# All five order tables of a decoder-layer kernel laid out anew, with the same operations

## The chip, the cores and the metric

One Trainium2 chip, 8 cores in two dies of four. Every core runs the same program on its own two of the 16 batch entries, with all the weights, and the cores exchange nothing. The metric is the device time in microseconds (us) of the slowest core.

## What is computed

One decoder layer over x of 16 x 256 x 512, in float32, with three sublayers, each followed by a layer norm without weights:

```python
x = layernorm(x + differential_attention(x))   # 16 heads, two softmaxes a head over 256 keys,
                                               # p1 v - lambda p2 v, RMS norm over a head, times Wo
x = layernorm(x + cross_attention(x, ctx))     # 16 heads over the 256 channels; 512 positions
x = layernorm(x + silu(x Wu) * (x Wg) Wd)      # 512 -> 2048 -> 512, weights rounded to -1, 0, 1 times
                                               # the mean of |W| of the whole matrix
```

The ternary rounding needs the mean absolute value of each 512 x 2048 matrix before the first rounded weight can be used.

## The kernel before

**Staging.** There are four phases: (batch 0, stage 1), (1, 1), (0, 2), (1, 2); stage 1 is the self-attention and stage 2 the cross-attention. The feed-forward part of batch 0 is woven into the last phase, that of batch 1 ends the kernel. Each engine runs a list of named steps in exactly the order that its own table in `ORDER_TEXT` gives ("pe" TensorE, "act" ScalarE, "dve" VectorE, "pool" GpSimd, "sp" the DMA queue of SyncE). A name has a kind, the batch, often the stage, and a number: `A:0.2.5` is maxima item 5 of batch 0, stage 2; `S:1.1.6.0-1` stands for two steps. An engine never takes a step out of turn: whatever waits at the head of a list holds up all that stands behind it on that engine. Semaphore waits are worked out from the tables (class `Signal`: a step waits for the count at which the step it depends on has passed), and so are the PSUM banks (`banks()`), so another order gives other wait counts and other banks with no other edit.

**The attention steps.** `QKP`/`QK`/`QKL` make Q and K (product on PE, high half on ACT, low half on DVE; every matrix is kept as two float16 halves). `OPS:b.st.i.w` are three DMAs on SP that place half i of Q (w=0) or K (w=1) in the operands `q_op` and `k_op`. `A` is a score product on PE (L686 or L691) into a ring of three PSUM banks, whose row maxima DVE takes (L1181, L1184). When the items of a group are done, `T` turns the maxima (PE L699, DVE L1191) and SP puts them into a row of `q_op` (L577). `S` then makes the scores with the maximum taken off (PE L710, L716), `S` on ACT the exponentials (L948), `SUB` on POOL the low half of the probabilities in stage 1 (L1018), `AV` on PE the product with V (L748, L736), `AVE` on ACT clears its one bank (L964). The first `S` on PE of a group waits for the DMA of its `T`. There are 5 groups in the first phase and 4 in each other; the first S of group g in stage 2 is `S:b.2.8g.0`.

**After a stage.** `R1`, `R1M`, `R1B` (DVE, two instructions each, L1199 to L1221; POOL L1044 to L1051) are division, difference and RMS norm of a quarter of the heads, `ATP` and `OPP` transposition and output product, `LN1`, `LN1S`, `LN1N` (L1244 to L1253) the layer norm, `X1` and `X1L` its halves, `Q2P`, `K2P`, `V2P` the products of stage 2. Stage 2 has `R2`, `XTP`, `OTP`, `OP2P`, `LN2*` and `FTP` in their place, and `UGP` (L799) and `DN` (L816) are the feed-forward products.

**Weights.** `LWX` and `LWO` (SP) load 1 MB each, for cross-attention and for Wo; `W:6` and `W:5` (ACT L846 and L848, then POOL) split them. `W:6` ends with an exponential (L852) that waits for `LAM` on DVE (L1095, L1096). `XC` loads the context, `LOADX` the residual. `WD:0-47` load the feed-forward weights in 512 KB pieces into four stages, the first 24 for `WA` (ACT L864, absolute sums), the last 24 for `WR` and `WQ` (ACT L875, L882). `WD:n` waits until its stage is free.

## Time and profile before

| | |
|---|---|
| time, median of 2 runs | 349.9 us (348.31 to 351.5) |
| the profiled execution | 351.69 us, span of its slowest core 349.9 us |
| spans of the 8 cores | 343.5 to 349.9 us |
| granted TensorE clock | 0.981 to 0.992 |
| busy: PE, DVE, ACT, POOL | 90%, 72%, 71%, 35% of the span |
| matmuls | 2496 |

The profiled execution took 1.8 us more than its longest span, and 1.8 us more than the median of the runs. All views are of core 4, the slowest, where no other is named.

### The profile page before, as it was taken

The page shows a single profiled execution, that of the slowest core. Times are in us where ns is not written, and L with a number is a line of the kernel's source. Part 1 is how long each engine was busy: PE and PEld are TensorE (multiplying, and loading weights), DVE is VectorE, ACT ScalarE, POOL GpSimd, SP SyncE. Part 2 cuts the span into 40 slices and gives each one's busy share as a digit, 9 for nine tenths or more (in the row PEclk, how much of TensorE's full clock was granted, in tenths as well). Part 3 has the DMA queues.
Part 4 walks back from the last instruction along what each step waited for, and adds up shares of the span by engine and source line. Part 5 has one row for each costly group of instructions (what it writes and reads, how often), then busy time and mean ns, then how long its engine had stood idle before and what let it go on. Part 6 is the DMA issues. An engine that isn't in the chain of part 4 may idle for free.

```text
span 349.9 us, 6600 instructions; the slowest of 8 cores (343.5 to 349.9 us)
## 1 busy us (share of the span) xinstructions
PE 314.5 (90%) x2496; PEld 183.8 (53%) x2496; DVE 250.2 (72%) x480; ACT 248.7 (71%) x435; POOL 121.9 (35%) x91
## 2 busy tenths in 40 slices
PE   0896799799998767899999999999999999999993
PEld 0672488566555444333433433475556744788641
DVE  1565978979988699988877999966621757184823
ACT  3469499679998487999877999968778891144300
POOL 8924797994969497410300000000000001000000
PEclk9999899999999899999999999999999999999998
DMA  7997365867886612622260055500024100000101
GB/s 194 295 299 177 120 242 146 273 213 221 248 281 179 184 44 61 211 81 101 67 207 0 3 149 184 179 3 0 2 60 122 60 3 0 3 0 2 59 3 60
DMA packets 17905, 41.42 MB, mean 118 GB/s; under 512 B 2897, under 2 KB 9042, under 8 KB 17490
## 3 DMA queue, kind: packets, MB, share of 16 engines
q1 hardware_dynamic: 17296, 40.97, 38.3%
q8 instruction: 20, 0.33, 0.4%
q10 hardware_dynamic: 578, 0.04, 0.1%
q14 instruction: 11, 0.09, 0.1%
HBM read 33.59 MB, written 1.05 MB: 99 GB/s over the span
## 4 chain that ended last, share of the span: by engine, by line
PE 64%; DVE 13%; DMA 9%; ACT 8%; issue 4%; POOL 1%; SPq 1%; POOLq 0%; ACTq 0%; DVEq 0%
PE ps_f L598 8%; PE ps_v L736 8%; PE ps_s L716 7%; PE ps_s L799 7%; PE ps_a L691 7%; PE ps_a L799 6%; PE ps_a L816 4%; DVE mcol L1184 4%; DMA hid<-in_ctx_in 4%; PE ps_f L799 4%; ACT area_prob L948 3%; ACT area_act L864 3%; DVE mcol L1181 2%; DMA area_ops<-qk_l 2%; PE ps_v L748 2%
## 5 line engine op out<-in xcount | busy, mean ns | idle before, releaser
L948 ACT ACTIVATE area_prob<-ps_s 128x512 f32<-128x512 f32 x192 | 104.1, 618 | 16.9 <-PE ps_s L716 11.8
L1184 DVE TENSOR_REDUCE mcol<-ps_a 128x1 f32<-128x512 f32 x128 | 80.9, 683 | 10.5 <-PE ps_a L691 10.4
L1018 POOL TENSOR_TENSOR area_prob<-area_prob 128x1024 f16<-128x1024 f32 x32 | 60.9, 1924 | 13.9 <-ACT area_prob L948 13.9
L1056 POOL TENSOR_TENSOR rstd<-var,small 128x1 f32<-128x1 f32 x8 | 5.4, 677 | 134.0 <-DVE var L1088 134.0
L691 PE MATMUL ps_a<-area_ops 127*128 127x512 f16 x128 | 42.7, 386 | 5.9 <-DVE mcol L1184 3.6
L1181 DVE TENSOR_REDUCE mcol<-ps_a 128x2 f32<-128x512 f32 x64 | 40.4, 681 | 6.2 <-PE ps_a L686 6.0
L716 PE MATMUL ps_s<-area_ops 128*128 128x512 f16 x128 | 42.0, 381 | 1.2 <-ACT area_prob L948 0.5
L691 PEld LDWEIGHTS ps_a<-area_ops 127*128 127x128 f16 x128 | 12.0, 98 | 29.3 <-DVE mcol L1184 18.7
L686 PE MATMUL ps_a<-area_ops 127*128 127x256 f16 x128 | 22.2, 281 | 5.8 <-DVE mcol L1181 4.1
L875 ACT ACTIVATE area_act<-area_act,small 128x1024 f32<-128x1024 f32 x24 | 27.2, 1181 | 0.0
L882 ACT ACTIVATE w<-area_act,round_col 128x1024 fp8e4<-128x1024 f32 x24 | 26.9, 1174 | 0.0
L864 ACT ACTIVATE area_act<-area_act 128x1024 f32<-128x1024 f32 x24 | 25.5, 1075 | 0.0
L964 ACT ACTIVATE sums<-ps_v 128x260 f32<-128x260 f32 (+1 forms) x40 | 17.6, 440 | 9.0 <-PE ps_v L748 8.5
L799 PE MATMUL ps_s<-fx_h,w 128*128 128x256 f16 x104 | 23.5, 272 | 0.0
L799 PE MATMUL ps_s<-fx_l,w 128*128 128x256 f16 x104 | 23.5, 272 | 0.0
L710 PE MATMUL ps_s<-area_ops 128*128 128x256 f16 x128 | 21.9, 290 | 1.8 <-ACT area_prob L948 1.1
L716 PEld LDWEIGHTS ps_s<-area_ops 128*128 128x128 f16 x128 | 12.1, 97 | 20.3 <-ACT area_prob L948 13.3
L748 PE MATMUL ps_v<-values,area_prob 128*128 128x65 f16 x512 | 20.9, 194 | 2.1 <-ACT sums L964 1.4
L748 PEld LDWEIGHTS ps_v<-values,area_prob 128*128 128x128 bf16 (+1 forms) x512 | 18.9, 98 | 5.3 <-ACT sums L964 2.4
L799 PE MATMUL ps_a<-fx_l,w 128*128 128x256 f16 x96 | 21.6, 272 | 0.0
L799 PE MATMUL ps_a<-fx_h,w 128*128 128x256 f16 x96 | 21.6, 272 | 0.0
L1061 POOL TENSOR_TENSOR rstd<-var,small 128x1 f32<-128x1 f32 x4 | 2.4, 598 | 51.1 <-DVE var L1088 51.1
(219 smaller groups left out, 692.3 us busy)
## 6 DMA issues: line engine op xcount, KB each, us to landing
area_act<-in_w_ffn SPq DMA_DIRECT2D x48, 512.0 KB, 4.6
area_ops<-qk_h SPq DMA_DIRECT2D x32, 128.0 KB, 2.6
area_prob<-in_wa SPq DMA_DIRECT2D x4, 512.0 KB, 10.2
area_ops<-qk_l SPq DMA_DIRECT2D x16, 128.0 KB, 2.5
hid<-in_xT SPq DMA_DIRECT2D x2, 512.0 KB, 6.1
area_prob<-in_wa SPq DMA_DIRECT2D x1, 1024.0 KB, 14.0
area_act<-in_wx SPq DMA_DIRECT2D x1, 1024.0 KB, 16.7
hid<-in_ctx_in SPq DMA_DIRECT2D x2, 512.0 KB, 10.3
```

What stands on the lines that cost most here:

```text
L598: last = pe.matmul(dst, a, c, start=k == 0 and j == 0, stop=k == n - 1 and j == 2)
L691: last = pe.matmul(bank_a(s), q_op[0:ROWS_A, i * P:(i + 1) * P], k_op[0:ROWS_A, h * D:(h + 1) * D], start=True, stop=True)
L716: last = pe.matmul(bank(s), k_op[0:ROWS_B, h * D + kb * P:h * D + kb * P + P], q_op[0:ROWS_B, h * D:(h + 1) * D], start=True, stop=True)
L736: last = pe.matmul(ps_v[32 * j:32 * j + 32, :], v2[b][:, kb * HEADS + 4 * g + j, :], prob32[(turn(s) - 1 + j // 2) % N32][:, j % 2 * BANK: ...
L748: last = pe.matmul(ps_v[:, r * 65:(r + 1) * 65], part[:, col:col + P], v1[b][:, kb * HEADS + c, :], start=start, stop=True, skip_group_che ...
L799: last = pe.matmul(bank(s)[:, w * T:(w + 1) * T], w8[:, w, k * E + e * P:k * E + e * P + P], half[:, k * T:(k + 1) * T], start=k == 0 and ...
L864: act.activation(w_stage[i % STAGES], w_stage[i % STAGES], ACT.Abs, accum_out=part_sums[:, i // W_PIECES, i % W_PIECES:i % W_PIECES + 1])\
L875: act.activation(w_stage[n % STAGES], w_stage[n % STAGES], ACT.Copy, scale=inv_sc[:, w:w + 1], bias=ROUND)\
L948: act.activation(prob32[t % N32][:, half * BANK:(half + 1) * BANK], bank(s), ACT.Exp, scale=SCALE)\
L1018: pool.tensor_tensor(prob_lo[t % NPL], prob32[t % N32], prob_hi[t % N32], ALU.subtract)\
L1181: dve.tensor_reduce(mcol[:, g, 2 * n:2 * n + 2], bank_a(s).rearrange("p (t k) -> p t k", t=TB), AX.X, ALU.max).then_inc(a_free.sem, 1)
L1184: dve.tensor_reduce(mcol[:, g, n:n + 1], bank_a(s), AX.X, ALU.max).then_inc(a_free.sem, 1)
```

## The change

Only the five texts of `ORDER_TEXT` change. Every table has the same steps as before, each once, in another order; waits and bank numbers follow from that. The tables were laid by a search against a model of the kernel which now also has stretches of TensorE at half rate, instructions of DVE and POOL that wait for each other, and six sets of load times. None of that is in the kernel, which has the order alone. The parts that the prediction speaks of:

```diff
     "pe": """
-        QKP:0.0.0-1 QKP:0.1.0-1 QKP:0.2.0-1 QKP:0.3.0-1 BT VVP:0.0.0 VVP:0.1.0 VVP:0.0.1 VVP:0.1.1 A:0.1.0-7 A:0.1.12
...
-        QKP:1.2.0-1 A:0.1.31 AV:0.1.6 S:0.1.9.1 S:0.1.10.0-1 T:0.1.4 A:1.1.0 S:0.1.11.0 A:1.1.1 AV:0.1.7 QKP:1.3.0
-        A:1.1.2-3 S:0.1.11.1 S:0.1.12.0-1 QKP:1.3.1 S:0.1.13.0-1 A:1.1.4-5 AV:0.1.8 A:1.1.6-7 S:0.1.14.0-1 AV:0.1.9
...
-        A:1.1.27-28 AV:1.1.3 T:1.1.2 OPP:0.0 S:1.1.6.1 S:1.1.7.0-1 OPP:0.1 A:1.1.29 AV:1.1.4 A:1.1.30-31 V2P:0.1
-        AV:1.1.5 S:1.1.8.0-1 Q2P:0.0 AV:1.1.6-7 T:1.1.3 Q2P:0.1 AV:1.1.8 A:0.2.0 S:1.1.9.0-1 WSP S:1.1.10.0-1 A:0.2.1
...
-        A:0.2.29-31 OPP:1.1 S:0.2.7.0-1 T:0.2.1 AV:0.2.3 AV:0.2.5 AV:0.2.7 A:0.2.32 S:0.2.8.0-1 S:0.2.9.0 A:0.2.33-34
...
-        A:1.2.60-62 UGP:0.5.1 AV:1.2.15 A:1.2.63 S:1.2.19.0-1 UGP:0.6.0-1 S:1.2.20.0-1 UGP:0.7.0-1 S:1.2.21.0 T:1.2.3
-        S:1.2.21.1 AV:1.2.17 AV:1.2.19 S:1.2.22.0-1 UGP:0.8.0 S:1.2.23.0-1 UGP:0.8.1 S:1.2.24.0-1 UGP:0.9.0
...
+        QKP:0.0.0-1 BT QKP:0.1.0-1 QKP:0.2.0-1 QKP:0.3.0-1 VVP:0.0.0 VVP:0.1.0 A:0.1.0 VVP:0.0.1 VVP:0.1.1
...
+        S:0.1.10.0 A:0.1.31 S:0.1.10.1 AV:0.1.6 QKP:1.2.1 AV:0.1.7 T:0.1.4 A:1.1.0 S:0.1.11.0-1 A:1.1.1
+        QKP:1.3.0-1 S:0.1.12.0 AV:0.1.8 A:1.1.8 S:0.1.12.1 A:1.1.2 AV:0.1.9 VVP:1.0.0 S:0.1.13.0 A:1.1.3-5
...
+        A:1.1.28 AV:1.1.4 T:1.1.2 S:1.1.6.1 OPP:0.1 S:1.1.7.0-1 S:1.1.8.0 AV:1.1.5 V2P:0.1 A:1.1.29-30 AV:1.1.6
+        S:1.1.8.1 A:1.1.31 S:1.1.9.0-1 Q2P:0.0 T:1.1.3 AV:1.1.7 Q2P:0.1 S:1.1.10.0-1 S:1.1.11.0 AV:1.1.8
...
+        T:0.2.0 AV:1.1.13 A:0.2.19-20 AV:1.1.14-15 S:0.2.0.0-1 A:0.2.21 S:0.2.1.0-1 ATP:1.0 A:0.2.22 S:0.2.2.0-1
...
+        OPP:1.0 A:0.2.29-31 S:0.2.6.1 OPP:1.1 S:0.2.7.0-1 T:0.2.1 A:0.2.32 AV:0.2.5 AV:0.2.7 A:0.2.33
+        S:0.2.8.0-1 S:0.2.9.0 A:0.2.34 S:0.2.9.1 A:0.2.35-36 S:0.2.10.0 Q2P:1.0 A:0.2.48 S:0.2.10.1 S:0.2.11.0
...
+        A:0.2.45 V2P:1.0 A:0.2.46 A:0.2.52 A:0.2.47 S:0.2.15.1 V2P:1.1 T:0.2.2 A:0.2.53-55 K2P:1.0 A:0.2.56-57
+        S:0.2.16.0-1 S:0.2.17.0 A:0.2.58-59 AV:0.2.13 AV:0.2.15 S:0.2.17.1 A:0.2.60 S:0.2.18.0-1 A:0.2.61-62
...
+        A:1.2.45-46 UGP:0.0.1 S:1.2.14.1 A:1.2.47 S:1.2.15.0 XTP:1.0 S:1.2.15.1 A:1.2.53-54 T:1.2.2 AV:1.2.11
+        AV:1.2.13 AV:1.2.15 A:1.2.55 S:1.2.16.0-1 A:1.2.56 UGP:0.1.0 A:1.2.57 S:1.2.17.0 UGP:0.1.1 UGP:0.2.0
...
+        AV:1.2.19 AV:1.2.21 T:1.2.3 S:1.2.22.1 S:1.2.23.0 UGP:0.7.0 S:1.2.23.1 UGP:0.7.1 S:1.2.24.0 UGP:0.8.0
...
     "act": """
-        W:0 XS:0 W:1-4 QK:0.0-2 CS:0 BS QK:0.3 W:5 VV:0.0-1 W:6 S:0.1.0.0-1 S:0.1.1.0 XS:1 S:0.1.1.1 S:0.1.2.0
...
-        S:1.1.5.0-1 WA:19 S:1.1.6.0 WA:20-21 S:1.1.6.1 S:1.1.7.0-1 AVE:1.1.4 WA:22 X1:0.0-1 V2:0.1 S:1.1.8.0 AVE:1.1.5
...
+        W:0 XS:0 W:1-3 BS QK:0.0-1 W:4 QK:0.2 CS:0 QK:0.3 W:5 VV:0.0-1 W:6 S:0.1.0.0-1 XS:1 S:0.1.1.0-1
...
+        S:1.1.6.0 WA:20 S:1.1.6.1 AVE:1.1.5 S:1.1.7.0-1 X1:0.0 V2:0.1 X1:0.1 S:1.1.8.0-1 S:1.1.9.0 WA:21
...
     "dve": """
-        W:0 XSL:0 W:1-4 QKL:0.0-3 BS A:0.1.0-7 T:0.1.0 A:0.1.12 T:0.1.1 VVL:0.0-1 A:0.1.13-14 LAM A:0.1.8 A:0.1.15
...
-        A:0.1.28-31 QKL:1.2 T:0.1.4 A:1.1.0-1 R1:0.1 R1M:0.1 R1B:0.1 A:1.1.2-6 QKL:1.3 A:1.1.7-8 T:1.1.0 A:1.1.9-10
...
-        Q2L:0.1 A:0.2.0 WSC A:0.2.1-8 R1B:1.1 A:0.2.9-19 T:0.2.0 R1:1.2 R1M:1.2 R1B:1.2 R1:1.3 R1M:1.3 R1B:1.3
...
+        W:0 XSL:0 W:1-3 QKL:0.0 BS QKL:0.1 W:4 QKL:0.2-3 A:0.1.0 VVL:0.0 A:0.1.1 A:0.1.4-6 A:0.1.2-3 A:0.1.7
+        T:0.1.0 A:0.1.12 VVL:0.1 T:0.1.1 A:0.1.13-14 A:0.1.8 A:0.1.15 LAM A:0.1.9-11 A:0.1.16 T:0.1.2 A:0.1.24
...
+        T:0.1.4 A:1.1.0 R1:0.1 R1M:0.1 R1B:0.1 QKL:1.3 A:1.1.1 A:1.1.8 A:1.1.2-7 VVL:1.0 T:1.1.0 A:1.1.9-12
...
+        A:1.1.29-31 T:1.1.3 Q2L:0.0 R1:1.1 R1M:1.1 WSP R1B:1.1 Q2L:0.1 A:0.2.0 WSC A:0.2.1-5 A:0.2.16 A:0.2.6-15
+        A:0.2.17-19 T:0.2.0 R1:1.2 R1M:1.2 R1B:1.2 R1:1.3 R1M:1.3 R1B:1.3 A:0.2.20-22 ATL:1.0 A:0.2.23-25
...
     "sp": """
-        XT:0 LWX XC:0 LWO OPS:0.1.0.1 OPS:0.1.0.0 OPS:0.1.1.1 XT:1 OPS:0.1.1.0 T:0.1.0-1 WD:0-1 T:0.1.2 LOADX:0 WD:2-4
...
+        XT:0 XC:0 LWO OPS:0.1.0.1 OPS:0.1.0.0 LWX OPS:0.1.1.1 OPS:0.1.1.0 XT:1 T:0.1.0-1 WD:0-1 T:0.1.2 WD:2-5
```

## Rows read from the trace of the kernel before

**Rows 1.** Spans and granted clocks of the cores.

```profile
core 4: 349.9 us, clock 0.986
...
core 7: 349.0 us, clock 0.990
```

**Rows 2.** Busy time by stretch, core 4: from:to, length, busy by engine, clock, DMA.

```profile
9.90:40.00 30.10, 25.82 (x157) 16.52 (x157) 18.66 (x28) 17.93 (x21) 17.58 (x11) 0.94 0.75 218
40.00:110.00 70.00, 64.20 (x746) 47.08 (x746) 61.60 (x111) 62.17 (x131) 58.94 (x40) 1.00 0.76 239
110.00:150.00 40.00, 31.01 (x280) 16.31 (x280) 34.73 (x65) 30.85 (x55) 26.98 (x21) 0.96 0.38 112
150.00:281.00 131.00, 130.56 (x878) 63.83 (x878) 95.75 (x189) 113.65 (x193) 5.68 (x6) 1.00 0.26 81
```

**Rows 3.** Chain of waits, 21 to 31 us: start, us, what.

```profile
25.16 4.38 DMA area_ops<-qk_l
```

**Rows 4.** Instructions of ACT in order of time, core 4, 31 to 40 us.

```profile
39.58 0.20 ACT L852 ACTIVATE small<-small 128x2 f32<-128x2 f32 x1 [4.44 <-DVE small L1096]
```

**Rows 5.** The same of ACT and PE on core 7, 55 to 61 us.

```profile
55.97 1.06 ACT L864 ACTIVATE area_act<-area_act 128x1024 f32<-128x1024 f32 x1 [1.62 <-DMA area_act<-in_w_ffn]
...
60.28 0.66 PE L748 MATMUL ps_v<-values,area_prob 128*128 128x65 f16 x16 [1.22 <-ACT sums L964]
```

**Rows 6.** DVE, POOL and PE around 66 us, core 4.

```profile
65.71 2.19 DVE L1211 SCALAR_TENSOR_TENSOR area_act<-area_act,small 128x256 f32<-128x256 f32 x1
...
65.72 1.89 POOL L1018 TENSOR_TENSOR area_prob<-area_prob 128x1024 f16<-128x1024 f32 x1
...
69.76 0.39 PE L686 MATMUL ps_a<-area_ops 127*128 127x256 f16 x2 [1.88 <-DVE mcol L1181]
```

**Rows 7.** ACT, the first step behind X1:0.1 of batch 0, core 4.

```profile
109.47 0.58 ACT L915 ACTIVATE wa_h<-ps_f 128x512 f32<-128x512 f32 x1
```

**Rows 8.** Chain of waits, core 4, 114 to 136 us.

```profile
114.14 4.04 DMA area_ops<-qk_l
...
126.33 1.93 DVE squares L1217
...
128.71 6.58 DVE mcol L1184 x11
```

**Rows 9.** DVE and PE where the maxima of stage 2 begin, core 4.

```profile
118.94 0.69 DVE L1184 TENSOR_REDUCE mcol<-ps_a 128x1 f32<-128x512 f32 x1 [1.58 <-PE ps_a L691]
...
129.36 0.39 PE L691 MATMUL ps_a<-area_ops 127*128 127x512 f16 x1 [2.58 <-DVE mcol L1184]
```

**Rows 10.** DVE on core 7, the same two instructions.

```profile
127.10 0.53 DVE L1217 TENSOR_TENSOR squares<-area_act 128x256 f32<-128x256 f32 x1
127.67 0.42 DVE L1221 TENSOR_REDUCE msq<-squares 128x8 f32<-128x256 f32 x1
```

**Rows 11.** PE from the first T to its scores, core 4.

```profile
34.42 0.27 PE L699 MATMUL ps_a<-ident,mcol 128*8 128x128 f32 x1 [0.20 <-DVE mcol L1181]
...
37.11 0.80 PE L710 MATMUL ps_s<-area_ops 128*128 128x256 f16 x3 [0.69 <-DMA area_ops<-mrow]
```

**Rows 12.** PE from T:0.2.1 to its scores, core 5.

```profile
150.43 0.27 PE L699 MATMUL ps_a<-ident,mcol 128*16 128x128 f32 x1
...
154.45 0.81 PE L716 MATMUL ps_s<-area_ops 128*128 128x512 f16 x3 [0.72 <-DMA area_ops<-mrow]
```

**Rows 13.** Chain of waits, core 4: the same T, and one UGP pair.

```profile
153.17 0.43 PE ps_s L716 x2
153.60 0.11 PE ps_a L699
153.71 2.71 PE ps_v L736 x24
...
156.88 0.81 PE ps_s L716 x3
...
228.39 1.77 PE ps_f L799 x16
```

More of the change, by code:

```diff
@@ new lines @@
+        QKP:1.3.0-1 S:0.1.12.0 AV:0.1.8 A:1.1.8 S:0.1.12.1 A:1.1.2 AV:0.1.9 VVP:1.0.0 S:0.1.13.0 A:1.1.3-5
+        VVP:1.0.1 A:1.1.6 S:0.1.13.1 A:1.1.7 S:0.1.14.0 AV:0.1.10 A:1.1.9 T:1.1.0 A:1.1.10 S:0.1.14.1 S:0.1.15.0
+        AV:0.1.11 A:1.1.11 S:0.1.15.1 A:1.1.12 ATP:0.0 A:1.1.13 AV:0.1.12 A:1.1.14-15 AV:0.1.13 S:1.1.0.0-1
+        VVP:1.1.0-1 AV:0.1.14 S:1.1.1.0-1 S:1.1.2.0 T:1.1.1 A:1.1.16-17 K2P:0.0 S:1.1.2.1 AV:0.1.15 S:1.1.3.0
+        AV:1.1.0 K2P:0.1 A:1.1.18 A:1.1.24 AV:1.1.1 A:1.1.19 S:1.1.3.1 S:1.1.4.0 V2P:0.0 A:1.1.20 S:1.1.4.1
@@ new lines @@
+        R1:0.2 ATL:0.0 A:1.1.13 R1M:0.2 A:1.1.14-15 VVL:1.1 T:1.1.1 A:1.1.16-17 R1B:0.2 K2L:0.0 R1:0.3 R1M:0.3
+        R1B:0.3 K2L:0.1 A:1.1.18 A:1.1.24 A:1.1.19-20 A:1.1.25 A:1.1.21-22 A:1.1.26 ATL:0.1 A:1.1.23 R1:1.0
+        R1M:1.0 LN1:0.0 A:1.1.27 T:1.1.2 LN1S:0.0 R1B:1.0 LN1:0.1 LN1S:0.1 LN1N:0.0 A:1.1.28 LN1N:0.1 X1L:0.0-1
+        A:1.1.29-31 T:1.1.3 Q2L:0.0 R1:1.1 R1M:1.1 WSP R1B:1.1 Q2L:0.1 A:0.2.0 WSC A:0.2.1-5 A:0.2.16 A:0.2.6-15
+        A:0.2.17-19 T:0.2.0 R1:1.2 R1M:1.2 R1B:1.2 R1:1.3 R1M:1.3 R1B:1.3 A:0.2.20-22 ATL:1.0 A:0.2.23-25
@@ L168 @@
[L168 to L169 removed]
+        CSL:0 W:5-6 SUB:0.1.0 XSL:1 SUB:0.1.1-9 R1B:0.0 R1N:0.0 SUB:0.1.10 R1B:0.1 SUB:0.1.11-12 R1N:0.1
+        SUB:0.1.13-15 SUB:1.1.0-1 R1B:0.2 SUB:1.1.2 R1N:0.2 R1B:0.3 R1N:0.3 SUB:1.1.3-5 LN1S:0.0 SUB:1.1.6
+        LN1S:0.1 R1B:1.0 SUB:1.1.7-8 VONES:0 SUB:1.1.9-13 R1N:1.0 SUB:1.1.14-15 R1B:1.1 R1N:1.1 R1B:1.2 R1N:1.2
@@ L170 @@
+        R1B:1.3 R1N:1.3 LN1S:1.0-1 CSL:1 VONES:1 LN2S:0.0-1 LN2S:1.0-1 FV:0.0-1 FV:1.0-1
     """,
     "sp": """
[L172 to L175 removed]
```

158 lines of the change are left out of this document (77 added, 81 removed).

## The prediction, made before the changed kernel was run

> **What bounds the kernel now.** I read the spans of the cores first, then the busy times by stretch, then the chain of waits, and at each gap of TensorE (PE) the instructions in order of time. The reader is to see three things. First, the metric is the slowest core, and two cores stand within 1 us of each other with different losses: core 4 at 349.9 us, core 7 at 349.0 [rows 1]. A gain on one of them alone moves the time by at most 0.9. Second, from 150 to 281 us PE is busy 130.6 of 131 us at the full clock [rows 2]; what follows is the feed-forward product, also on PE. There an order can only lose. The idle time lies before: 4.3 us of 30.1 from 9.9 to 40, 5.8 of 70 from 40 to 110, and 9.0 of 40 from 110 to 150, 19.1 together [rows 2]. Third, in those stretches DVE is nearly as full as PE (61.6 of 70 and 34.7 of 40), so PE idles mostly because an item's maxima are late.
>
> What each step costs on PE: 0.22 us for one A or S of stage 2 (two take 0.43), 0.90 for an AV (24 matmuls in three steps take 2.71), 0.11 for a T, 0.89 for a UGP (16 matmuls in two take 1.77) [rows 13]. By columns a QKP is 12 matmuls of 256 at 0.11 each, 1.3 us; a VVP six and a K2P seven of 512 at 0.22, 1.3 and 1.5. On DVE one A costs 0.60 (11 in 6.58) [rows 8].
>
> **The change, part by part.** No operation is added or taken away, so every term is a wait that goes, comes or moves.
>
> (a) *The start.* LWX (1 MB) goes behind the first Q and K placements on SP, and A:0.1.0 on PE goes ahead of VVP:0.0.1 and VVP:0.1.1. The last Q placement landed 4.38 us after its issue, at 29.5 [rows 3]. A megabyte at the 218 GB/s of this stretch [rows 2] is 4.8 us of loading that no longer stands ahead of it, so it lands up to 3 us earlier, 26.5. At 29.5 PE was done with all four VVPs; it now gets to A:0.1.0 two of them (2.6 us) sooner, by 26.9 at the latest, and is hardly held. DVE has that item and VVL:0.0 done early (1.2 us), but LAM now stands behind two more items (A:0.1.8 and A:0.1.15, 1.2 us); ACT's first exponential waits for LAM, 4.44 us of it now [rows 4]. What is left is the earlier W:5 on ACT, since LWO no longer follows LWX. I take -0.5. Bounds: -1 if DVE keeps its lead, and +1.7 if the placement lands no earlier: PE then holds two VVPs (2.6 us) behind A:0.1.0, of which DVE has about 0.9 in hand. The late LWX feeds W:6, which has the 4.44 us of rows 4 as cover; if it came later than that, each further us would be paid in full.
>
> (b) *The first feed-forward loads.* On SP, LOADX:0 (512 KB) stood ahead of WD:2 and WD:3 and now comes much later. On core 7 ACT waited 1.62 us for WD:2 and again for WD:3, and PE stood still for 1.22 us behind it [rows 5]. 512 KB at 239 GB/s is 2.1 us. I take -2.0 on core 7; core 4 had no such wait: 0. Bounds -2.4 and 0.
>
> (c) *A:1.1.5.* DVE's R1M:0.1 took 2.19 us in one instruction, because a subtraction of POOL (1.89) began at the same moment; PE stood 1.88 us before A:1.1.5 with its three banks full [rows 6]. In the new order DVE has R1, R1M and R1B of this quarter behind A:1.1.0, and PE has behind A:1.1.1 two QKP, two S, an AV, two A, another AV and a VVP before it needs a fourth bank: about 5.5 us of its own work against 3.3 to 5 of DVE's. -1.9 on core 4, cover enough even with the collision. Bounds -1.9 and 0. Without a row for core 7, 0 there.
>
> (d) *The second layer-norm half.* ACT's X1:0.1 now stands behind V2:0.1 (0.58 us [rows 7]), which waits for V2P:0.1 on PE. X1:0.1 leads to Q2P:0.0 and from there to the Q placement and the first maxima of stage 2. +0.4 on every core, bounds 0 and +0.6. S:1.1.8.1 to S:1.1.11.0 are moved ahead of A:0.2.0; they fill PE's waits for that path but don't shorten it, so I book nothing. In the before trace that placement took 4.04 us to land [rows 8]; with other loads around it -1.5 is possible on core 4. I book 0.
>
> (e) *R1B:1.1.* It stood between A:0.2.8 and A:0.2.9 on DVE. On core 4 its first instruction took 1.93 us and the maxima went on only at 128.7 [rows 8]; PE stood 2.58 us [rows 9]. On core 7 the same two took 0.53 and 0.42 [rows 10]. It now stands ahead of Q2L:0.1, where DVE is idle for 1.58 us [rows 9] waiting for the placement; that wait is the cover, and without it the cost comes back whole. What stands there is 2.4 us on core 4 and 0.9 on core 7. Against it, A:0.2.19 now comes after AV:1.1.13 on PE (+0.2), and T:0.2.0 waits for it on DVE. -2.2 and -0.7. Next in line is then the series of maxima itself, 0.60 each on DVE.
>
> (f) *Cover of the T trips in stage 2.* From T on PE to its first S there is a trip: DVE, SP, a DMA of one row. It took 2.7 us for T:0.1.0 [rows 11], 3.3 for T:0.2.1 on core 4 [rows 13], and 4.0 on core 5, where PE stood 0.72 for it [rows 12]. PE's work between the two is the cover. Counted in the new table: T:0.2.1 has two A and two AV, 2.4 us (three AV and an A before, 3.0); T:0.2.2 five A and a K2P, 2.7; T:1.2.2 three AV and an A, 3.0; T:1.2.3 three S and two UGP, 2.5; T:0.2.3, T:1.2.0 and T:1.2.1 about 3.4 each. In the old table all but T:0.2.1 had 4.8 or more. At a trip of 2.7 the stalls sum to 0.5, at 3.3 to 2.6, at 4.0 to 7.2. Loads are in flight around the first two (3.3: 0.9 and 0.6), hardly around the last two (0.2 together). 1.7, less the 0.3 that T:0.2.1 costs now: +1.4 on every core, bounds +0.2 and +6.9. PE has no idle time after this to pay it from.
>
> The rest of the tables (A items pulled out of their row, UGP and DN woven otherwise, the end of the last phase) I read through for a step whose source comes later than its place and found differences of 0.3 us at most either way; bounds -0.5 and +0.5, taken as 0.
>
> **Sum.** Core 4: -0.5 -1.9 +0.4 -2.2 +1.4 = -2.8, a span of 347.1. Core 7: -0.5 -2.0 +0.4 -0.7 +1.4 = -1.4, a span of 347.6. The slowest is then core 7, 2.3 us under the 349.9 of now. The profiled execution was 351.69 for a span of 349.9, and would be 349.4; it stood 1.8 over the median of the runs, and I put the difference to the median: 349.9 - 2.3 = 347.6, say 347.5.
>
> **The rivals.**
>
> 1. *The collisions of DVE and POOL come back elsewhere.* For: both big ones (2.19 and 1.93) are a matter of which began first, and POOL is as busy with subtractions as before, 58.9 of 70 us [rows 2]. Against: the new places have cover. It would give back 1.7 and 1.4 on core 4: -2.8 +3.1, 350.2. The Trainium skill, SBUF — State Buffer, section "Who interferes with whom", has the rule: the two engines share a pair of ports under an exclusive lock, a DVE instruction with two inputs from SBUF is kept out for the whole of a GpSimd instruction that reads SBUF, and "issue order, not op shape, decides who blocks". By that rule, the trace agrees in both rows, and each of the 24 steps R1, R1M and R1B in the new order can again lose up to one subtraction; it speaks against booking (c) and (e) for good, and the time by it would be that of this rival.
>
> 2. *Slower: the trips of T outlast their cover.* One mechanism, in stage 2, where PE is full. For: core 5 had 4.0 us [rows 12]. Against: core 4 3.3, and 2.7 with quiet queues. With 4.0 at all seven, core 4 gets -4.2 +6.9: 352.6. It decides the sign once the trip exceeds about 3.6 us.
>
> 3. *Far more is gained.* 19.1 us of PE's idle time lie before 150 us; my terms take 4 of them. If the placement of (d) lands 1.5 sooner, the clock stays whole (it was 0.96 from 110 to 150 [rows 2], and half-rate steps there lie behind DVE) and half-hidden waits go too, some 7 us go: 343.
>
> 4. *The order does nothing that can be measured*, each wait moved being replaced by one as long: 349.9.
>
> **How the numbers follow.** Forecast 0.47, rival 1 0.15, rival 2 0.13, rival 3 0.17, rival 4 0.08. The range takes in rival 1, 2 and 4 and most of rival 3: 342.5 to 352.5. What a measurement can tell from no change is about 2%, 7 us. Faster by more than that (under 342.9) needs rival 3 and a little more: 0.12. Slower by more (over 356.9) needs trips beyond 4 us: 0.04. Within: 0.84.
>
> **What would show it.** (a) A:0.1.0 on PE by 27 us and no gap over 0.5 ahead of VVP:0.0.1. (b) On core 7 no wait of ACT for WD:2 or WD:3. (c) No PE gap over 0.5 at A:1.1.2 to A:1.1.7. (d) X1:0.1 right behind V2:0.1. (e) DVE from A:0.2.0 to T:0.2.0 without an R1B between. (f) PE gaps released by the row DMA (area_ops from mrow) at the first S of T:0.2.1, T:0.2.2 and T:1.2.3. PE in 150 to 281 must show idle time that it hasn't now, if (f) is right. What would make me wrong: a new long wait in the feed-forward weave, or loads late on all cores.

## The result, and the profile after

The change makes the kernel slower: 363.41 us median (360.46 to 366.2, 11 runs) against 349.82 before, ratio **1.037 [1.032, 1.043]**. The prediction said 347.5 with a range up to 352.5. The profiled execution took 363.31 us; its slowest core is core 1. Medians are of all runs, while ratios and their 95% intervals are of fast runs alone (those in which no die ran at a lower clock and that stayed within 1.5% of the fastest), so that a ratio is not the quotient of the two medians. First the spans of the cores, as in [rows 1].

```profile
core 1: 361.5 us, clock 0.974
...
core 3: 348.8 us, clock 0.989
...
core 5: 359.0 us, clock 0.973
```

No core but 3 and 6 (349.6) is under 354; the median core rose from 347.4 to 354.6. Then the busy time by stretch on core 1, with the columns of [rows 2].

```profile
9.90:40.00 30.10, 25.45 (x161) 16.36 (x161) 20.86 (x29) 17.93 (x20) 17.77 (x11) 0.94 0.77 223
40.00:110.00 70.00, 60.71 (x690) 44.51 (x691) 59.10 (x97) 57.62 (x120) 53.75 (x36) 0.95 0.70 204
110.00:150.00 40.00, 32.01 (x318) 17.10 (x317) 36.58 (x74) 30.81 (x59) 34.76 (x26) 1.00 0.55 159
150.00:281.00 131.00, 124.83 (x791) 57.51 (x790) 97.07 (x187) 111.63 (x186) 5.69 (x6) 0.97 0.28 81
```

PE is idle 9.3 us from 40 to 110 where it was 5.8, and 6.2 from 150 to 281 where it was 0.4. To compare all cores I use one figure below, PE's **lost time**: from the start of each step to the start of the next, less what that step takes at the full clock, summed over a stretch. It holds idle time and half-rate time alike. Medians over the eight cores, in us, one profiled execution each:

```
kernel              0-42 42-65 65-85 85-100 100-122 122-150 150-185 185-230 230-360  all
before              10.2   1.5   2.5    1.7     3.5     7.7     1.6     2.2     1.6 34.6
after               10.6   3.5   3.6    4.3     2.6    10.7     2.4     2.7     1.7 42.2
e3 old, then new    10.4   1.2   1.8    1.6     5.1     7.6     3.0     1.7     1.5 35.3
e4 new, then old    11.4   3.0   3.2    4.1     2.9    11.7     2.1     2.1     1.9 42.2
e6 loads            10.9   3.6   3.8    4.5     2.5    10.2     2.2     2.7     1.7 42.6
e8 R1B:1.1          10.0   1.4   1.8    1.7     7.1     8.7     1.6     2.2     1.7 36.4
e14 WSC first       10.5   1.7   2.4    1.2     4.8     8.3     1.6     2.1     1.6 34.6
e15 R1B behind T    10.9   1.9   1.9    1.6     3.9     8.1     1.6     2.1     1.6 34.2
e16 LWX late        11.9   2.7   2.0    1.3     3.5     8.1     1.6     2.2     1.6 35.7
e19 LAM, R1B        10.3   1.4   1.9    1.5     3.8     7.9     1.6     2.1     1.6 33.2
```

Most of the 7.6 us lie in the first 150 us; the stretches behind it have 1.4 more than before. The longest of the new waits are followed below, each at the step that stands there. Lines of the changed kernel are 14 higher than before, those of e6, e7 and e12 8 higher.

**The start.** In the chain of waits of core 1 the last placement takes 2.46 us where it took 4.38 [rows 3], and A:0.1.0 starts at 27.68.

```profile
25.09 2.46 DMA area_ops<-qk_l
...
27.68 0.38 PE ps_a L700 x2
```

T:0.1.0 comes 1.4 us earlier (34.1 against 35.5, medians). But ACT's first exponential comes later, 41.1 against 40.7. The instructions of core 5 in order of time show why:

```profile
33.87 1.91 ACT L860 ACTIVATE wx_h<-area_act 128x2048 f16<-128x2048 f32 x1 [3.63 <-DMA area_act<-in_wx]
...
37.66 4.06 POOL L1043 TENSOR_TENSOR wx_l<-area_act,wx_h 128x2048 f16<-128x2048 f32 x1 [5.78 <-ACT area_act L862]
38.01 3.75 DVE L1109 TENSOR_TENSOR lam_sb<-lam_sb 128x32 f32<-128x32 f32 x1
...
42.02 0.20 ACT L866 ACTIVATE small<-small 128x2 f32<-128x2 f32 x1 [4.44 <-DVE small L1110]
```

LAM's first instruction, 32 columns, stands 3.75 us on DVE until POOL's subtraction of W:6 ends. ACT waits 4.44 us, as long as in [rows 4]. W:6 is late because LWX is: ACT waits 3.63 us for it. PE pays at S:0.1.1.1, whose bank the late exponential has to free: 0.8 to 2.2 us are lost there on seven cores, against 0.9 to 1.1 on four before. On core 0:

```profile
40.91 0.39 PE L724 MATMUL ps_s<-area_ops 128*128 128x256 f16 x2 [2.08 <-ACT area_prob L962]
```

**The feed-forward loads.** ACT on core 1, which answers to [rows 5], then PE, then SP's issues:

```profile
91.42 1.06 ACT L878 ACTIVATE area_act<-area_act 128x1024 f32<-128x1024 f32 x1 [2.91 <-DMA area_act<-in_w_ffn]
```

```profile
92.90 0.67 PE L762 MATMUL ps_v<-values,area_prob 128*128 128x65 f16 x16 [2.16 <-ACT sums L978]
```

```profile
79.65 1.74 SPq L576 DMA_DIRECT2D area_ops<-qk_h  x2
...
83.96 1.07 SPq L556 DMA_DIRECT2D area_act<-in_w_ffn  x2
```

The waits for WD:2 and WD:3 are gone, but WD:13 is late. It stands behind the two placements OPS:1.1.1, as it did before, and is issued at 83.96 (80.6 to 86.2 over the cores, 78.5 to 83.9 before); ACT's list holds the scores' sums behind it, and PE waits for those: 1.6 to 2.5 us are lost at AV:0.1.15 on four cores (1, 2, 5, 7). Cores 0 and 4, which lose 1.2 and 2.4 at S:1.1.4.0 instead, wait there for the row of T:1.1.1.

**A:1.1.5, and the quarter behind it.** DVE, POOL and PE of core 1, as in [rows 6]:

```profile
69.24 2.00 DVE L1231 TENSOR_TENSOR squares<-area_act 128x256 f32<-128x256 f32 x1
```

```profile
68.89 2.07 POOL L1032 TENSOR_TENSOR area_prob<-area_prob 128x1024 f16<-128x1024 f32 x1
```

```profile
72.34 0.39 PE L612 MATMUL ps_f<-wa_h,fx_h 128*128 128x512 f16 x1 [1.43 <-DVE qk_l L1124]
```

No gap stands at A:1.1.5 any more. The collision is there still, in R1B:0.1, and what it delays is QKL:1.3, which now stands behind it: PE waits 1.4 to 1.6 us for it at VVP:1.0.0, on seven cores.

**Where stage 2 begins.** DVE, then PE, of core 1 (answers to [rows 8 to 10]; R1B:1.1 is the first two lines, the third is one instruction of WSC):

```profile
123.13 0.41 DVE L1231 TENSOR_TENSOR squares<-area_act 128x256 f32<-128x256 f32 x1
123.58 0.42 DVE L1235 TENSOR_REDUCE msq<-squares 128x8 f32<-128x256 f32 x1
...
125.56 1.89 DVE L1180 TENSOR_TENSOR small<-small 128x1 f32<-128x1 f32 x1
```

```profile
128.51 0.39 PE L705 MATMUL ps_a<-area_ops 127*128 127x512 f16 x1 [1.93 <-DVE mcol L1198]
...
142.94 0.59 PE L730 MATMUL ps_s<-area_ops 128*128 128x512 f16 x2 [2.07 <-DMA area_ops<-mrow]
```

R1B:1.1 takes 0.87, about the 0.9 that the prediction read on core 7. But WSC, six instructions on one to three numbers, takes 2.74 instead of 1.0 (over 2.7 on six cores), and PE stands at A:0.2.4. T:0.2.0's row is now issued behind OPS:0.2.1.1: PE waits 1.5 to 2.9 at S:0.2.0.0 on six cores.

**The row trips and A:1.2.0.** PE of core 1 at the first S of T:0.2.1 ([rows 11 to 13]) and at A:1.2.0:

```profile
161.84 0.81 PE L730 MATMUL ps_s<-area_ops 128*128 128x512 f16 x3 [0.70 <-DMA area_ops<-mrow]
...
195.17 0.59 PE L705 MATMUL ps_a<-area_ops 127*128 127x512 f16 x1 [5.24 <-DMA area_ops<-qk_l]
```

Core 1 alone stands 5.24 us there (core 5 1.8, core 2 0.6, the rest less). With the half-rate time behind it this is most of why core 1 is 7 us over the median core in this execution: from 185 to 200 us it loses 7.9 us, the median core 1.4. In the other eleven runs the slowest core is 3.2 to 8.7 over the median one, and it is core 0, 1, 2, 5, 6 or 7; there is no trace of those. The chain of waits has a placement of 7.96 us ahead of it:

```profile
187.08 7.96 DMA area_ops<-qk_l
```

In the kernel before the same placement was issued at 181.65 on core 4 for an A:1.2.0 at 184.8; here at 187.08 for one that PE reaches at 189.9. And a long gap is paid for twice. By stretch on core 1, the 3.7 us behind this one (columns of [rows 2]):

```profile
195.10:198.80 3.70, 3.63 (x11) 1.17 (x15) 2.26 (x4) 1.68 (x3) 0.00 (x0) 0.50 0.23 92
```

The granted clock is 0.50, half of 2.4 GHz: A and S of 0.22 us take 0.43.

### The profile page after: what moved, and what is told of

Same layout as the page of the kernel before. It is cut to its first block, busy times and chain, and to the rows that moved or that the text cites. A ratio compares the mean times of both kernels' runs of the same rounds, so it can differ in the third digit from the quotient of the medians.

```text
span 361.5 us, 6599 instructions; the slowest of 8 cores (348.8 to 361.5 us)
## 1 busy us (share of the span) xinstructions
PE 317.7 (88%) x2496; PEld 184.5 (51%) x2496; DVE 255.2 (71%) x480; ACT 250.9 (69%) x435; POOL 124.9 (35%) x91
## 4 chain that ended last, share of the span: by engine, by line
PE 60%; DMA 12%; POOL 7%; DVE 7%; issue 6%; ACT 4%; SPq 2%; POOLq 0%; DVEq 0%; ACTq 0%
PE ps_f L612 8%; PE ps_v L750 7%; PE ps_s L730 7%; PE ps_s L813 6%; PE ps_a L830 6%; PE ps_a L705 6%; PE ps_f L813 5%; PE ps_a L813 4%; DMA area_prob<-in_wa 4%; DMA area_act<-in_w_ffn 4%; POOL area_prob L1032 4%; DMA area_ops<-qk_l 3%; DVE mcol L1195 3%; PE ps_v L762 2%; PE ps_a L700 2%
## 5 line engine op out<-in xcount | busy, mean ns | idle before, releaser
L962 ACT ACTIVATE area_prob<-ps_s 128x512 f32<-128x512 f32 x192 | 105.3, 611 | 21.6 <-PE ps_s L730 15.7
L705 PE MATMUL ps_a<-area_ops 127*128 127x512 f16 x128 | 41.5, 389 | 8.5 <-DMA area_ops<-qk_l 5.2
L700 PE MATMUL ps_a<-area_ops 127*128 127x256 f16 x128 | 23.6, 291 | 2.3 <-DVE mcol L1195 1.8
L994 ACT ACTIVATE tanh_b<-ps_s,small 128x256 f32<-128x256 f32 x13 | 6.2, 479 | 17.6 <-DVE hid L1283 9.5
L830 PE MATMUL ps_a<-w,wa_h 128*128 128x512 fp8e4 x48 | 18.3, 381 | 0.0
```

The costliest lines, as they stand in the source:

```text
L700: last = pe.matmul(bank_a(s)[:, tb * T:(tb + 1) * T], q_op[0:ROWS_A, i * T + tb * P:i * T + tb * P + P], k_op[0:ROWS_A, i * T:(i + 1) * T] ...
L705: last = pe.matmul(bank_a(s), q_op[0:ROWS_A, i * P:(i + 1) * P], k_op[0:ROWS_A, h * D:(h + 1) * D], start=True, stop=True)
L830: last = pe.matmul(bank(s), half[:, e * T + tb * P:e * T + tb * P + P], w8[:, 2, e * D:(e + 1) * D], start=e == 0 and half is hid_h[b], st ...
L962: act.activation(prob32[t % N32][:, half * BANK:(half + 1) * BANK], bank(s), ACT.Exp, scale=SCALE)\
```

## The experiments

Eighteen kernels in five rounds (e2 to e5, e6 to e9, e10 to e13, e14 to e16, e17 to e19); those of one round shared a chip and the runs of the kernel before, and chips differ from round to round. But for one edit in e17 to e19, all of them only move names in the order tables. "Lost" is always the lost time of above, a little more than the gap in the trace.

**Which engine's tables, which part of the time.** First the kernel before with SP's new table alone (e2), then the old order up to A:0.2.0 and the new one behind it (e3), then the reverse (e4).

```diff
 e2  - sp: old table                      + sp: new table
 e3  - all five, A:0.2.0 and later: old   + new
 e4  - all five, ahead of A:0.2.0: old    + new
```

> The four engine tables of before, with the DMA table of after alone. Theory A (the DMA table itself is bad: loads and placements issued too late): most of the 13.6 us of loss shows, 357 us or more against 349.8. Theory B (the loss is in how the engines' own orders use up the time between a placement or load and its user): the old engine orders have room, and the time is 350 to 353 us.

375.09 us, 1.071 [1.064, 1.078]. The order of the loads is fitted to the other four tables: with the old ones it costs twice what the whole change costs (lost time 54.6, of it 8.7 from 185 to 230).

> All five tables in the order of before up to the first maxima of stage 2 (A:0.2.0), the rest in the order of after. By PE's lost time in the trace of after, about 4 us of its loss against before lie ahead of that point and 4 to 10 behind it. Theory B with most of it behind: 355 to 359 us. Rival (the early part sets everything, what follows only inherits it): 350 to 352 us.

358.12 us, 1.017 [1.000, 1.033]. Of the cores of the profiled execution one stands out, core 7 with 355.9 us; no other is over 349.6.

> The reverse: the order of after up to A:0.2.0, then the order of before. If the two parts add up, this and the run before share the 13.6 us: 353 to 357 us. If the early part sets everything, 362 us.

360.74 us, 1.029 [1.021, 1.038]. 1.7 and 2.9% are together somewhat more than the 3.7 of the whole, and the interval of e3 reaches 1.000. The lost time of the median core tells the two parts apart. With the new order ahead of A:0.2.0 alone (e4) it is 42.2 us, as in the changed kernel, and the median span is 354.5 against 354.6; 11.7 of it lie from 122 to 150 us, where nearly all steps are already in the old order. With the new order behind A:0.2.0 alone (e3) it is 35.3, 0.7 over before, and the median span is 349.3. So the part ahead of A:0.2.0 makes the loss that all cores share, and what the part behind adds shows in single cores. e13, further on, cuts earlier, at about 57 us: 1.020 with the new start alone. A seam can add a wait of its own, so the split is rough.

**Repairing single waits of the changed kernel.** e5 brings K2P:1.0 and the placements OPS:1.2.0 forward:

```diff
 pe:  - ... V2P:1.1 ... K2P:1.0      + ... K2P:1.0 ... V2P:1.1
 sp:  - T:0.2.2 WD:34-35 OPS:1.2.0.1 OPS:1.2.0.0
      + T:0.2.2 OPS:1.2.0.1 OPS:1.2.0.0 WD:34-35
```

> The tables of after, with K2P:1.0 moved ahead of T:0.2.2 (V2P:1.1 takes its place, K2 and K2L with it) and OPS:1.2.0 on the DMA queue ahead of WD:34 and WD:35. Theory B names this placement: its last DMA is issued 2.6 us before PE comes to A:1.2.0, behind 1 MB of loads, and on the slowest core of after PE stood 5.2 us there. Expected: that wait gone on every core, 358 to 360 us against 363.4. Rival (the wait of core 1 is an accident of that execution): 362 to 364 us.

361.52 us, 1.034 [1.029, 1.039]. No gap over 0.7 is left at A:1.2.0 on any core, and the worst core comes down to 359.3 us. In its place 1.1 us stand at A:0.2.55 on all cores and 0.9 to 1.9 at S:0.2.21.0 on five. The median core keeps 354.6, and 1.034 can't be told from the 1.037 of the changed kernel: the wait at A:1.2.0 is not what sets the time.

e6 puts the loads first:

```diff
 sp:  - T:1.1.0 OPS:1.1.1.1 OPS:1.1.1.0 WD:13-14
      + T:1.1.0 WD:13-14 OPS:1.1.1.1 OPS:1.1.1.0
```

> The changed kernel, with WD:13 and WD:14 ahead of the placements OPS:1.1.1.1 and OPS:1.1.1.0 in SP's table, nothing else. On the slowest core of the changed kernel WD:13 was issued at 83.96 us behind these two and ACT stood 2.91 us before WA:13, with PE gaps behind it at AV:0.1.15, V2P:0.0 and S:1.1.4.0. Theory L (late feed-forward loads are a cause of the loss): ACT's wait before WA:13 falls below 0.5 us on every core, PE's lost time from 85 to 100 us (2.9 us per core more than before the change, by the median) falls by 1.5 to 3, ratio to the kernel before 1.030, range 1.022 to 1.036. Rival (the wait only moves: the maxima of that quarter or the next placement are as late): the ACT wait goes but PE's lost time summed over 65 to 112 us stays within 0.7 of that of the changed kernel, ratio 1.037.

364.9 us (361.84 to 368.7), 1.03 times the median before, with no interval; lost time 42.6. ACT's wait and the gap at AV:0.1.15 are gone on all cores. A new one stands before A:1.1.16, 1.0 to 3.5 us on all eight, where the changed kernel had none over 0.7. PE of core 4:

```profile
92.65 1.01 PE L694 MATMUL ps_a<-area_ops 127*128 127x256 f16 x4 [2.23 <-DMA area_ops<-qk_l]
```

The rival holds: the placement is now what is late. Loads and placement share one queue, and both are due in the same 8 us.

e7 puts all repairs together (e5 and e6 too).

```diff
 dve: - R1:0.1 R1M:0.1 R1B:0.1 QKL:1.3     + QKL:1.3 R1:0.1 R1M:0.1 R1B:0.1
      - A:0.2.0 WSC A:0.2.1-5 ... A:0.2.9  + A:0.2.0-5 ... A:0.2.9 WSC
 sp:  - OPS:0.2.1.1 T:0.2.0                + T:0.2.0 OPS:0.2.1.1
```

> The changed kernel with every wait that its trace shows as new taken out at its place: e6's loads; QKL:1.3 back ahead of R1:0.1 on DVE; WSC behind A:0.2.9, where POOL has no subtraction; T:0.2.0 back ahead of OPS:0.2.1.1 on SP; and e5's move of K2P:1.0 and of the placements OPS:1.2.0. Theory W (the loss is the sum of a handful of single waits, each with its step): gains of 1 us at VVP:1.0.0, 1.5 to 3 from 85 to 100 us, 1.7 at WSC, 1.5 ahead of S:0.2.0.0, 1 to 5 at A:1.2.0 on the cores that had it; the time falls to between 350 and 355 us, ratio 1.00 to 1.015. Rival D (the order is worse in many small places; what is taken from one wait comes back at the next item, since DVE's series of maxima sets the pace): ratio 1.02 or above, and PE's lost time, median 42 us per core in the changed kernel, stays above 40.

369.66 us, 1.052 [1.044, 1.060]: worse by 1.5% than what it repairs. The gap at VVP:1.0.0 became 0.8 to 1.9 at A:1.1.3, on all eight. WSC, moved to where no subtraction was expected, met one there too and took 2.4 us on every core. The largest part is my own: ACT holds WR:0 until WSC is done, and everything else of ACT stands behind it; 5.2 us are lost at AV:1.1.12 on every core. On core 0, ACT and then PE:

```profile
140.34 2.19 ACT L883 ACTIVATE area_act<-area_act,small 128x1024 f32<-128x1024 f32 x2 [5.04 <-DVE small L1176]
```

```profile
142.85 1.06 PE L756 MATMUL ps_v<-values,area_prob 128*128 128x65 f16 x16 [5.05 <-ACT sums L972]
```

e12 moves WSC the other way; on SP it has T:0.2.0 ahead of OPS:0.2.1.1, as e7.

```diff
 pe:  - AV:1.1.7 Q2P:0.1 ... A:0.2.0-2 WSP      + AV:1.1.7 WSP Q2P:0.1
 dve: - R1:1.1 R1M:1.1 WSP R1B:1.1 Q2L:0.1 A:0.2.0 WSC
      + WSP R1:1.1 R1M:1.1 WSC R1B:1.1 Q2L:0.1 A:0.2.0
```

> The changed kernel, with two places alone: WSP on PE ahead of Q2P:0.1 and on DVE ahead of R1:1.1, WSC behind R1M:1.1; and on SP T:0.2.0 ahead of OPS:0.2.1.1. Theory W (single waits add up): the gap of 2.1 us at A:0.2.4 goes on the six cores that had it, the 1.7 to 3.1 at S:0.2.0.0 falls below 0.7; ratio 1.027, range 1.020 to 1.032. Rival (both waits are passed on, as the waits for WD:13 were in e6): the two gaps go, others of the same size come within 10 us behind them (ATP:1.1, S:0.2.8.0, A:1.2.0), ratio 1.037.

370.61 us, 1.058 [1.052, 1.064]. WSC takes 1.02 on every core and the gap at A:0.2.4 is gone, yet 3.0 us are lost at WSP and 4.4 at Q2P:0.1, on all cores. WSP now stands ahead of its own source: DVE's sum for it waits for ACT's last absolute sum. Q2P:0.1 follows WSP in the same PSUM bank, which is free only when WSC has read it, and on DVE WSC stands behind R1:1.1 and R1M:1.1. DVE and PE of core 1:

```profile
124.23 0.18 DVE L1167 TENSOR_REDUCE small<-lam_sb 128x3 f32<-128x24 f32 x1 [1.97 <-ACT area_act L872]
```

```profile
124.56 0.35 PE L796 MATMUL ps_f<-small,ones 128*128 128x3 f32 x2 [2.85 <-DVE small L1167]
129.22 0.61 PE L606 MATMUL ps_f<-act_h,wx_h 128*128 128x512 f16 x1 [4.31 <-DVE small L1176]
```

At S:0.2.0.0 four cores lose less than 0.7, where two did in the changed kernel.

**Term (e), on the kernel before.**

```diff
 dve: - R1:1.1 R1M:1.1 Q2L:0.1 A:0.2.0 WSC A:0.2.1-8 R1B:1.1 A:0.2.9
      + R1:1.1 R1M:1.1 R1B:1.1 Q2L:0.1 A:0.2.0 WSC A:0.2.1-9
```

> The kernel before, with R1B:1.1 moved ahead of Q2L:0.1 in DVE's table: term (e) of the prediction alone. Prediction's theory: the maxima run on from A:0.2.0 to T:0.2.0 without a break, 1 to 2.4 us less from 122 to 140 us on every core, PE's gap at A:0.2.12 gone, ratio 0.994, range 0.991 to 0.998. Rival (a collision with POOL comes back at another step, WSC first of all, which took 2.75 us in the changed kernel against 1.0): WSC takes 2.7 us or more, PE's lost time from 122 to 140 us is unchanged within 0.5, ratio 1.000.

354.45 us, 1.010 [1.006, 1.015], where I had booked 0.7 to 2.2 us of gain. The median of the kernel before is 353.62 in this round; the clearer measure is the mean span of all cores over all runs, 350.1 against 346.6. The profiled execution is the longest of the six, 359.87 us, through core 2 with 358.1; core 7 has 350.1. The gap at A:0.2.12 is gone on all cores, and 3.5 to 3.7 us are lost at A:0.2.4 on all. Instructions in order of time: first DVE and POOL of the kernel before, on core 7 and on core 0, then DVE, POOL and PE of e8 on core 7.

```profile
121.56 0.16 DVE L1166 TENSOR_TENSOR small<-small 128x1 f32<-128x1 f32 x1
```

```profile
121.76 5.59 POOL L1018 TENSOR_TENSOR area_prob<-area_prob 128x1024 f16<-128x1024 f32 x3 [2.83 <-ACT area_prob L948]
```

```profile
118.98 0.16 DVE L1166 TENSOR_TENSOR small<-small 128x1 f32<-128x1 f32 x1
```

```profile
119.04 3.74 POOL L1018 TENSOR_TENSOR area_prob<-area_prob 128x1024 f16<-128x1024 f32 x2 [5.02 <-ACT area_prob L948]
```

```profile
118.09 1.56 DVE L1164 TENSOR_SCALAR small<-small 128x3 f32<-128x3 f32 x1
...
119.75 1.75 DVE L1166 TENSOR_TENSOR small<-small 128x1 f32<-128x1 f32 x1
```

```profile
117.74 3.74 POOL L1018 TENSOR_TENSOR area_prob<-area_prob 128x1024 f16<-128x1024 f32 x2 [2.80 <-ACT area_prob L948]
```

```profile
122.55 0.39 PE L691 MATMUL ps_a<-area_ops 127*128 127x512 f16 x1 [3.39 <-DVE mcol L1184]
```

Before, WSC's last product of two inputs, L1166, began 0.06 to 0.29 us ahead of POOL's SUB:1.1.9 (0.19 on core 7, 0.06 on core 0) and took 0.16 us on all cores, also on the four where the subtraction began before it was through. R1B:1.1 makes WSC 0.8 us later against SUB:1.1.9. It now meets SUB:1.1.9 (one instruction waits 1.56) and SUB:1.1.10 (another waits 1.75), and takes 4.0 us instead of 1.0, on all eight cores. By the rule of the Trainium skill, SBUF — State Buffer, "Who interferes with whom", the engine that issues first has the shared pair of ports for its whole instruction and the other is blocked; the trace agrees, DVE goes on within 0.05 us of each subtraction's end. And behind the gap of 3.39 PE runs at half rate:

```profile
123.40:126.90 3.50, 3.50 (x27) 2.04 (x26) 2.81 (x6) 3.04 (x6) 3.03 (x2) 0.53 0.00 0
```

e9 adds term (b).

```diff
 sp:  - T:0.1.2 LOADX:0 WD:2-4 T:0.1.3     + T:0.1.2 WD:2-4 LOADX:0 T:0.1.3
```

> e8 and, on SP, LOADX:0 moved behind WD:4: terms (b) and (e) alone, on the kernel before. Prediction's theory: ACT's waits before WA:2 and WA:3 (1.62 us each on core 7) go, PE's lost time from 42 to 65 us falls by up to 2 us on the cores that had them, the spread of the spans narrows; ratio 0.990, range 0.986 to 0.996. Rival: LOADX:0 now delays the loads behind it (WD:5, WD:6) or the placement OPS:1.1.0.1, and the wait comes back there: ratio that of e8 within 0.003.

356.23 us, 1.016 [1.008, 1.023]. It gains nothing over e8. ACT's waits for WD:2 and WD:3 are gone on all cores, but in e8's profile they are only 0.8 us at most, so whether (b) is worth anything stays open.

e10 is the kernel before with an early R1B:1.1 and an early WSC; e11 is e10 with R1M:0.1 and R1B:0.1 spread among the maxima.

```diff
 e10 pe:  - T:1.1.3 Q2P:0.1 ... WSP              + T:1.1.3 WSP Q2P:0.1
     dve: - R1M:1.1 Q2L:0.1 A:0.2.0 WSC          + R1M:1.1 WSC R1B:1.1 Q2L:0.1 A:0.2.0
 e11 dve: - R1:0.1 R1M:0.1 R1B:0.1 A:1.1.2-4     + R1:0.1 A:1.1.2-3 R1M:0.1 A:1.1.4 R1B:0.1
```

> The kernel before, with R1B:1.1 ahead of A:0.2.0 as in the run e8, but WSC too: on PE WSP goes ahead of Q2P:0.1, on DVE WSC and R1B:1.1 follow R1M:1.1, where POOL has no subtraction for 2.8 us (118.9 to 121.8 on core 7). In e8 WSC began just after SUB:1.1.9 and took 4.0 us on every core. Collision theory: WSC takes 1.0, R1B:1.1 0.9 to 1.0, the PE gaps at A:0.2.4 (3.5) and A:0.2.12 (1.3 to 2.7) are both gone, PE's lost time from 112 to 140 us falls by 1 to 2.5 against before; ratio 0.995, range 0.990 to 1.000. Rival (the maxima are late anyway, since the placement sets them): WSC is short, but a gap of the same size stands at A:0.2.0 or at the first S of T:0.2.0, ratio 1.000.

356.7 us, 1.018 [1.014, 1.022]. WSC 1.02, R1B:1.1 0.87, the gaps at A:0.2.4 and A:0.2.12 gone, as the collision theory said, and the time worse: Q2P:0.1 waits 3.6 us on all cores, since its bank is WSP's and WSC frees it late, as in e12; WSP itself doesn't wait here. PE of core 4:

```profile
116.90 0.61 PE L598 MATMUL ps_f<-act_h,wx_h 128*128 128x512 f16 x1 [3.56 <-DVE small L1168]
```

> e10, and on DVE R1:0.1, R1M:0.1 and R1B:0.1 no longer in a row: A:1.1.2 and A:1.1.3 ahead of R1M:0.1, A:1.1.4 ahead of R1B:0.1. Collision theory: whatever a subtraction holds up is one step with banks freed before it; PE's gap at A:1.1.5 (1.6 to 2.1 us on four cores before) falls below 1 and nothing new over 0.7 appears from 60 to 85 us; ratio 0.992, range 0.986 to 0.998. Rival (DVE's total work up to QKL:1.3 is what PE waits for): the gap moves to A:1.1.6 to A:1.1.8 or VVP:1.0.0 at the same size; ratio that of e10.

359.62 us, 1.028 [1.023, 1.032]. The gap of A:1.1.5 moved to A:1.1.7 (1.1) and A:1.1.8 (1.8), and now stands on nearly all cores, since R1M:0.1 collides on all eight (2.7 us) where it did on two.

e14 is the clean test. It is e8 with one S moved, so that POOL's subtraction starts later:

```diff
 pe:  - A:0.2.0 S:1.1.9.0 S:1.1.9.1 WSP
      + A:0.2.0 S:1.1.9.0 WSP S:1.1.9.1
```

> e8 (the kernel before with R1B:1.1 ahead of Q2L:0.1), and on PE WSP ahead of S:1.1.9.1 instead of behind it. In e8 SUB:1.1.9 on POOL, which starts when the exponential of S:1.1.9.1 is there, began at 117.74 us on core 7 and WSC on DVE at 117.91, and WSC took 3.98; in the kernel before WSC began 0.65 ahead of SUB:1.1.9 and took 1.01. Collision theory (who begins first decides, nothing else is wrong in e8): SUB:1.1.9 begins behind WSC, WSC takes 1.0 to 1.2 us, the gap of 3.5 us at A:0.2.4 shrinks below 1, the ratio falls from 1.010 to 0.996, range 0.991 to 1.001. Rival (the maxima are late for another reason): WSC short, but the PE gap remains at A:0.2.1 to A:0.2.5 or comes at A:0.2.12 again, ratio 1.005 to 1.012.

353.11 us, 1.004 [0.999, 1.008]. Core 7, DVE and POOL:

```profile
115.86 0.16 DVE L1166 TENSOR_TENSOR small<-small 128x1 f32<-128x1 f32 x1
```

```profile
116.29 3.74 POOL L1018 TENSOR_TENSOR area_prob<-area_prob 128x1024 f16<-128x1024 f32 x2 [3.85 <-ACT area_prob L948]
```

WSC takes 1.01 on all eight cores and no gap over 0.7 is left at A:0.2.4 or A:0.2.12. That settles the collision of e8. It does not bring the gain: the ratio is 1, between the two ranges expected, with 1.0 us now at WSP and 1.0 at A:0.2.24 on most cores. From A:0.2.0 to OPP:1.0 PE takes 27.8 us by the median, against 26.0 before and 31.1 in e8. From A:0.2.0 to T:0.2.0 it takes 13.2, against 13.1 before, although R1B:1.1 is no longer in between. DVE of core 7 around Q2L:0.1 (L1125) and the first maxima (L1184) shows where that time went, in the kernel before and in e8, which has R1B:1.1 at the same place as e14:

```profile
119.91 0.69 DVE L1125 SCALAR_TENSOR_TENSOR qk_l<-ps_f,qk_h 128x512 f16<-128x512 f32 x1
120.52 0.68 DVE L1184 TENSOR_REDUCE mcol<-ps_a 128x1 f32<-128x512 f32 x1
```

```profile
116.38 0.42 DVE L1221 TENSOR_REDUCE msq<-squares 128x8 f32<-128x256 f32 x1
116.72 0.68 DVE L1125 SCALAR_TENSOR_TENSOR qk_l<-ps_f,qk_h 128x512 f16<-128x512 f32 x1
117.31 0.68 DVE L1184 TENSOR_REDUCE mcol<-ps_a 128x1 f32<-128x512 f32 x1
```

In the kernel before DVE is idle ahead of the first maxima on cores 0 and 4 alone (1.76 and 1.58 us), behind Q2L:0.1; on the other six nothing is idle on either side of Q2L:0.1. So R1B:1.1, put ahead of it, has no cover there. The first maxima start 1.25 to 1.37 us behind PE's A:0.2.0 in e8 and 1.27 to 1.40 on seven cores of e14, against 0.46 to 0.62 before: the 0.8 us that the series no longer pays in its middle it pays at its head.

e15 puts R1B:1.1 behind T:0.2.0 in the kernel before.

```diff
 dve: - A:0.2.8 R1B:1.1 A:0.2.9-19 T:0.2.0 R1:1.2     + A:0.2.8-19 T:0.2.0 R1B:1.1 R1:1.2
```

> The kernel before, with R1B:1.1 out of the series of maxima altogether, behind T:0.2.0 on DVE; all that stands ahead of A:0.2.9 is as before, so WSC stays at 1.0. Prediction's theory of term (e): PE's gap at A:0.2.12 (1.3 us on six cores, 2.7 on two) goes, T:0.2.0 and S:0.2.0.0 come 1.0 to 2.4 us earlier; ratio 0.996, range 0.991 to 0.999. Rival (R1B:1.1 collides with POOL's own R1B or delays R1:1.2 and A:0.2.20): the gain is given back at S:0.2.0.0 to A:0.2.24, ratio 1.000 or above.

352.7 us, 1.001 [0.997, 1.006]. With R1B:1.1 out of the series and no collision, T:0.2.0 is 0.9 us earlier after A:0.2.0 (12.2 against 13.1), and OPP:1.0 0.6 later (26.6 against 26.0): 1.0 us comes back at A:0.2.24. Term (e) brings nothing that could be measured even where nothing collides.

**The start.** e13 has the order of the changed kernel up to the exponential of S:0.1.8 and that of before behind it.

```diff
 e13 - all five, ahead of 57 us: old     + new
```

> The changed kernel's order of all five engines up to about 57 us (the first exponential of S:0.1.8), the order of before from there on: term (a) and (b) of the prediction with what else the new start brings. Prediction's theory: 0.5 us less from 0 to 42 us, 0 to 2 us less from 42 to 65; ratio 0.996, range 0.990 to 1.000. Rival (the new start is itself a part of the loss; the changed kernel had about 0.5 more from 30 to 42 us and 1.5 more from 42 to 65): ratio 1.006, range 1.003 to 1.012.

357.35 us, 1.020 [1.016, 1.026]; 4.5 us lost from 42 to 65, of which 1.9 to 2.5 at A:0.1.31, the seam, on six cores. That seam wait is part of the 1.020. e16 moves LWX alone:

```diff
 sp:  - XT:0 LWX XC:0 LWO OPS:0.1.0.1 OPS:0.1.0.0 OPS:0.1.1.1
      + XT:0 XC:0 LWO OPS:0.1.0.1 OPS:0.1.0.0 LWX OPS:0.1.1.1
```

> The kernel before, with LWX behind the placement OPS:0.1.0.0 on SP, nothing else: term (a)'s first move alone. Prediction's theory: the placements land up to 3 us earlier, A:0.1.0 comes without a gap, and ACT's W:6 still comes in time: 0.0 to 1.0 us less up to 42 us, ratio 0.998, range 0.995 to 1.001. Rival (LWX so late holds W:5 or W:6 on ACT and with them VVP:0.0.0 or the first exponential): 1 to 2.5 us more up to 42 us, ratio 1.003 to 1.008.

356.07 us, 1.011 [1.003, 1.019]. The rival's loss, and more than its range, at two places. First, T:0.1.0 comes 1.3 us earlier (34.2), but PE loses 2.4 to 3.9 us ahead of S:0.1.0.0 on all cores (0.9 at most before), waiting for the row of T:0.1.0. PE of core 4:

```profile
37.66 1.01 PE L710 MATMUL ps_s<-area_ops 128*128 128x256 f16 x4 [2.12 <-DMA area_ops<-mrow]
```

From 34 to 36 us the DMA engines of core 4 move 242 GB/s, where they moved nothing in the kernel before: the row is under way together with the late loads. That these delay it fits, and no run separates it. In the changed kernel this wait stands on core 5 alone (1.55 us idle there, 0.12 at most on the others). Second, the exponential comes 0.8 later (41.5), and 0.8 to 2.2 us are lost at S:0.1.1.1 on six cores. Core 4, POOL, DVE and ACT:

```profile
36.98 4.06 POOL L1029 TENSOR_TENSOR wx_l<-area_act,wx_h 128x2048 f16<-128x2048 f32 x1 [5.13 <-ACT area_act L848]
```

```profile
37.25 3.83 DVE L1095 TENSOR_TENSOR lam_sb<-lam_sb 128x32 f32<-128x32 f32 x1
```

```profile
33.20 1.91 ACT L846 ACTIVATE wx_h<-area_act 128x2048 f16<-128x2048 f32 x1 [3.72 <-DMA area_act<-in_wx]
```

ACT waits 3.72 us for LWX, W:6 is late, its subtraction on POOL is late, and LAM, which began 1.0 us earlier than before (37.25 against 38.27), is done later (41.1 against 39.3).

e17 takes LAM out of that place in the kernel before, e18 in the changed one; e19 adds e15 to e17.

```diff
 dve: - BS A:0.1.0-7 ... A:0.1.14 LAM     + BS LAM A:0.1.0-7 ... A:0.1.14
 act, in step W: 
     if i == W_O:
         act.wait_ge(s_pool, 3)
+        act.wait_ge(s_lam, 1)
+        act.activation(lam2, lam2, ACT.Exp).then_inc(s_lam_exp, 1)
 ...
-    if i == W_X:
-        act.wait_ge(s_lam, 1)
-        act.activation(lam2, lam2, ACT.Exp).then_inc(s_lam_exp, 1)
```

> The kernel before, with LAM on DVE behind BS (DVE idles there 3.96 us on core 4, 26.1 to 30.1, and POOL is idle until 30.65) and ACT's exponential of two numbers (L852) at the head of W:5. Theory (the first exponential waits for LAM, which waits for POOL's subtraction of W:6): ACT's idle 4.44 us ahead of S:0.1.0.0 shrinks to 1.5 to 2.5, since T:0.1.0's row lands at 37.1; ACT starts S:0.1.0.0 1.5 to 3 us earlier, PE's lost time from 30 to 65 us falls by 1 to 2 us; ratio 0.996, range 0.991 to 0.999. Rival (PE is paced there by DVE's maxima, 0.60 each, and ACT's head start is passed on to nobody): the exponential is early and PE's lost time is unchanged within 0.5; ratio 1.000.

352.36 us, 0.997 [0.992, 1.002]. On core 2, DVE and ACT:

```profile
26.30 0.19 DVE L1094 TENSOR_TENSOR lam_sb<-lam_sb 128x32 f32<-128x32 f32 x1
```

```profile
37.41 1.08 ACT L947 ACTIVATE area_prob<-ps_s 128x512 f32<-128x512 f32 x2 [1.99 <-PE ps_s L710]
```

LAM takes 0.19 in its first instruction, ACT waits 1.99 instead of 4.44 and for PE now, and the exponential is 2.0 us earlier (38.7 against 40.7, medians). The lost time up to 65 us is unchanged, as the rival said; that PE goes at DVE's pace there fits, and is not shown further.

> The changed kernel with the same two edits. Theory (LAM is what makes the new start lose): the first exponential comes at 36 to 38 us instead of 38.9 to 43, PE's lost time from 30 to 65 us (10.5 to 11 per core by the median) falls by 2 to 3 us; ratio 1.029, range 1.022 to 1.034. Rival (the loss sits in the order of DVE and SP behind 42 us): ratio 1.037 within 0.004, the exponential early and the gaps at VVP:1.0.0 and AV:0.1.15 as long as before or longer.

368.16 us (364.14 to 370.47), 1.045 times the median before, no interval. It says nothing on LAM: the new table has BS four steps earlier on DVE, which stood 5 us inside LAM for ACT's exponential (20.7 to 25.7 on core 1), and PE lost 4.4 us or more at VVP:0.0.0 on all cores. The question whether the new start gains with LAM out of its way stays open.

> e17 and, on DVE, R1B:1.1 behind T:0.2.0 as in e15. If single waits add up: 0.995 or less, 0.001 to 0.003 under e17. If e17 gives nothing: 0.999 to 1.004, as e15 (1.001).

350.28 us, 0.997 [0.993, 1.001], the lowest lost time of all kernels (33.2) and the lowest median core (345.8 against 347.4). If it beats the kernel before, it is by less than could be measured.

## Why the prediction was wrong

The prediction was 347.5 us and the result is 363.41. The mechanism that I trusted, that each wait can be costed by itself and the rest of an order read through for free, failed. By its steps:

- **The rest of the tables, "differences of 0.3 us at most either way ... taken as 0".** This is the step that failed most. Lost at steps that I had given no price: 1.6 to 2.5 us at AV:0.1.15 for WD:13 on four cores, 1.2 and 2.4 at S:1.1.4.0 on the two others; VVP:1.1.0 and T:1.1.1 0.9 each, S:1.1.11.0 and AV:1.1.15 0.8 each on at least seven; S:0.2.0.0 1.7 to 3.1 on six; A:1.2.0 0.8 to 5.4 on three. I had looked for sources that come later than their place, one step at a time. In three of these (WD:13, S:0.2.0.0, A:1.2.0) a load, a placement and a row share SP's list, and the order around them had changed; what moved the others was not tested.
- **(a), -0.5.** The first half came as written: the placement in 2.46 us, A:0.1.0 at 26.2 to 28.0 on seven cores (29.7 on core 4, with 3.0 lost). The step "ACT's first exponential waits for LAM" was seen, and LWX's cover of 4.44 us was misread: that wait was itself the wait for W:6, through POOL's subtraction, so there was no cover. 0.4 us more are lost up to 42 us and 2.0 more from 42 to 65, by the median. e16: LWX alone costs 1.1%, part of it at the row of T:0.1.0.
- **(b), -2.0 on core 7.** The waits for WD:2 and WD:3 are gone; e9 against e8 shows no gain. The wait for WD:13 is not their successor: e9 has none.
- **(c), -1.9 on core 4.** The gap at A:1.1.5 went, the "5.5 us of cover" held. The collision went on to QKL:1.3 and VVP:1.0.0 (1.4 to 1.6 on seven cores, where the old gap stood on four). From 65 to 85 us 1.1 more are lost by the median.
- **(d), +0.4.** X1:0.1 stands directly behind V2:0.1, as written, but costs less: from LN1N:0.1 on DVE to Q2P:0.0 on PE it is 2.17 us on seven cores (2.68 on one) against 2.08. Behind it, from Q2P:0.0 to A:0.2.0, PE takes 6.9 us against 6.3 by the median; that stretch is not what (d) priced.
- **(e), -2.2 and -0.7.** R1B:1.1 took 0.87, and its move cost +1.0% by itself (e8). Two steps failed. The cover of 1.58 us was read on core 4 and stands behind Q2L:0.1, on two of eight cores; on the other six there is none. And WSC, which stands in the series of maxima and multiplies two inputs, was not thought of: e8 puts it into POOL's subtractions, 4.0 us instead of 1.0. Without that collision (e14, e15) the term is too small to be measured.
- **(f), +1.4.** The sign was right, the size too large: 150 to 185 us lost 0.8 more by the median, and not all of it at the trips. The gaps are at T:0.2.1 (0.7 to 1.2 on four cores) and once at T:0.2.2 (1.6); none at T:1.2.3.

Rival 1 had a mechanism that is there: above the 0.69, 0.48 or 0.42 us that each takes undisturbed, DVE's two-input instructions of R1, R1M and R1B stand 3.0 to 5.6 us per core in all in the kernel before and 6.7 to 10.4 in the changed one. But I put it at 350.2, by giving back what (c) and (e) had gained, and a collision is not bounded by the gain that it undoes: in e8 WSC lost 3.0 us on all cores, and PE of core 7 3.4 and then 3.5 us at half rate. Rival 2, the slower one, was not what happened; its 352.6 also lay just outside the 352.5 that was to take it in. A cost on all cores of 7.6, and a slowest core 7 us over the median, lay outside everything I summed. The experiments show the price of single moves and the part of the order that makes the loss. They don't add up to it: no repaired order came back to the time before, and how much of the 3.7% each wait makes stays open.

## What to carry over

In ten of the eighteen kernels (e5 to e8, e10 to e12, e14 to e16) the move did what it was made for at its place and a new wait stood at another step, mostly close behind; before booking a wait, find the next step on the same engine with the same source, and book only what the engine as a whole gets free. Where two engines can hold each other up, look at which instruction begins first in the old trace and by how much (here a lead of 0.06 to 0.29 us decided 3 us), since a step moved ahead of it can reverse that. A lead of 0.01 us tells nothing: in [rows 6] DVE's instruction is recorded that much ahead of the subtraction and waits all the same, with POOL's product before it running to 65.75. Cover read on one core is cover only if the others have it too, and only if it stands behind the same step. A wait that looks like cover for a load may already be that load's wait: follow it back to its source.

## What was not expected of the hardware

A DVE step of six instructions on 1 to 3 numbers took 4.0 us instead of 1.0, as two of its instructions each ended with a different POOL subtraction of 1.89 us (e8, all cores). One of them, L1164, has a single input tensor. And gaps of PE of 2.2 (e6, core 4), 3.4 (e8, core 7) and 5.2 us (the changed kernel, core 1) were each followed by 2.8 to 3.7 us at a granted clock of 0.50 to 0.53, so that a gap cost about 1.35 to 1.6 times what the trace shows as idle, which the terms of the prediction, priced one to one, left out.
